# Attention: probabilities times values, one block per group or three parts in three slots

### What is the reference?

```python
    scores = jnp.einsum('bhqd,bhkd->bhqk', q, k) * scale
    causal = jnp.triu(jnp.full((s, s), -jnp.inf, dtype=scores.dtype), k=1)
    scores = scores + causal
    attn = jax.nn.softmax(scores, axis=-1)
    out = jnp.einsum('bhqk,bhkd->bhqd', attn, v)
```

### What was edited?

The product with the values is made in three parts: key tile 0 in slot 2, key tile 1 in slot 3, key tiles 2 and 3 in slot 4. The accumulation stays open in its bank from slot 2 to slot 4, with the scores of slots 3 and 4 between its parts. ScalarE's copy comes in slot 4, and the turned output in slot 6. The last group of the last batch, behind the loops, is still one block.

```diff
@@ -27,6 +27,7 @@
 UNITS = 5
 GROUP_UNITS = UNITS * GH // 2
 LEAD = GROUP_UNITS + 8
+VALUE_TILES = {2: (0,), 3: (1,), 4: (2, 3)}
 
 
 QUERY_ORDER = (5, 6, 7, 0, 1, 2, 3, 4, 8, 9)
@@ -208,9 +209,9 @@
         if ahead < NG or has_next:
             steps.append(("rowmax", ahead, unit))
         if g > 0 or has_prev:
-            if u == 2:
-                steps.append(("values", g - 1))
-            if u == 5:
+            if u in VALUE_TILES:
+                steps.append(("values", g - 1, VALUE_TILES[u]))
+            if u == 6:
                 steps.append(("turn_out", g - 1))
         if u == 2 * GROUP_UNITS - LEAD + 1 and (g + 1 < NG or has_next):
             steps.append(("shift", g + 1))
@@ -550,7 +551,7 @@
                             reached(act, o_psum, n * NG + (g - 1))
                         nc.scalar.activation(probs[g % 2][:, pair, unit, :], t_bank[u % 2][:], ACT.Exp,
                                              scale=SCALE).then_inc(exp_done, 1)
-                    elif what == "values":
+                    elif what == "values" and step[2][-1] == TT - 1:
                         copy_values(*batch_group(n, step[1]))
                     elif what == "shift":
                         shift_rows(*batch_group(n, step[1]))
@@ -807,15 +808,16 @@
                                             start=i == 0, stop=True, skip_group_check=True)
                 last.then_inc(t_psum, 1)
 
-            def values(m, par, g):
-
-                pe.wait_ge(causal, (m * NG + (g + 1)) * (GH // 2))
-                reached(pe, o_copied, m * NG + g)
-                if g == 0:
+            def values(m, par, g, tiles):
+
+                if tiles[0] == 0:
+                    pe.wait_ge(causal, (m * NG + (g + 1)) * (GH // 2))
+                    reached(pe, o_copied, m * NG + g)
+                if tiles[0] == 0 and g == 0:
                     for i in range(VP):
                         put_away(m, ("project_v", i))
                 where = {(j, kt): (u, col) for u in range(GROUP_UNITS) for j, kt, col in key_units(u)}
-                for kt in range(TT):
+                for kt in tiles:
                     for j in range(GH):
                         u, col = where[j, kt]
                         queries = (TT - kt) * P
@@ -823,7 +825,8 @@
                                                 v_ones[par][:, kt, (g * GH + j) // GQA, :],
                                                 probs[g % 2][:, u // UNITS, u % UNITS, col:col + queries],
                                                 start=kt == 0, stop=kt == TT - 1, skip_group_check=True)
-                last.then_inc(o_psum, 1)
+                if tiles[-1] == TT - 1:
+                    last.then_inc(o_psum, 1)
 
             def misc_free(used, shifts):
 
@@ -868,7 +871,8 @@
                         m, g = batch_group(n, step[1])
                         row_scores(m, par if step[1] < NG else 1 - par, g, step[2])
                     elif what == "values":
-                        values(*batch_group(n, step[1])[:1], par if step[1] >= 0 else 1 - par, step[1] % NG)
+                        values(*batch_group(n, step[1])[:1], par if step[1] >= 0 else 1 - par, step[1] % NG,
+                               step[2])
                     elif what == "turn_out":
                         turn_out(*batch_group(n, step[1]), used, shifts)
                         used += 1
@@ -897,7 +901,7 @@
                     shift_turn(0, step[1], 0, 0)
             over_batches(pe, body)
             used, shifts = misc_base(B), B * NG
-            values(B - 1, (B - 1) % 2, NG - 1)
+            values(B - 1, (B - 1) % 2, NG - 1, range(TT))
             turn_out(B - 1, NG - 1, used, shifts)
             for c in range(HC):
                 turn_attn(B - 1, c, used + 1 + c, shifts)
```

### What does the profiler show before the change?

One profiled execution on the slowest core, in us unless ns is written; L12 is line 12 of the kernel. 1 busy time (PEld: TensorE's weight loads), 2 busy tenths in 40 slices (PEclk: granted clock), 3 DMA queues, 4 the chain that ended last, 5 costly groups with the idle time before them and its releaser, 6 DMA issues. The chain is left out here.

```text
span 2157.0 us, 36380 instructions
## 1 busy us (share of the span) xinstructions
PE 1973.8 (92%) x11890; PEld 1412.4 (65%) x11890; DVE 1233.8 (57%) x3725; ACT 963.0 (45%) x1667; POOL 504.3 (23%) x644
## 2 busy tenths in 40 slices
PE   7999898997599997699989899769999999999998
PEld 4566555654488886455555555457888778778886
DVE  5677675773588988466766667345434334243332
ACT  4676565663333333266656566424233232332322
POOL 0222221222033333012211112112222222222222
PEclk9999999997799999789999999779999999999999
DMA  1010011000300101100000010032000000000000
GB/s 44 21 31 12 22 31 32 31 21 21 107 30 30 58 29 40 33 24 18 22 32 31 32 31 21 20 119 63 30 1 30 11 20 30 2 30 10 11 20 10
DMA packets 74954, 65.36 MB, mean 30 GB/s; under 512 B 11536, under 2 KB 73248, under 8 KB 74784
## 3 DMA queue, kind: packets, MB, share of 16 engines
q1 hardware_dynamic: 74784, 63.09, 9.2%
HBM read 45.76 MB, written 16.78 MB: 29 GB/s over the span
## 5 line engine op out<-in xcount | busy, mean ns | idle before, releaser
L636 DVE CUSTOM_DVE_ANT_0 a_masked<-a_s,key_mask 128x512 bf16<-128x512 f32 (+3 forms) x1024 | 460.3, 485 | 177.2 <-PE a_s L794 173.9
L551 ACT ACTIVATE a_probs<-a_t 128x512 f32<-128x512 f32 x640 | 365.1, 593 | 137.0 <-PE a_t L806 132.2
L458 POOL TENSOR_SCALAR_AFFINE_SELECT a_probs<-a_probs 128x256 f32<-128x256 f32 (+1 forms) x384 | 175.1, 489 | 803.1 <-ACT a_probs L551 803.1
L794 PE MATMUL a_s<-a_k_stack,a_q_stack 64*128 64x512 f32 (+3 forms) x1024 | 323.1, 384 | 11.2 <-DVE a_row_max L636 9.2
L806 PE MATMUL a_t<-a_q_stack,a_k_stack 64*128 64x512 f32 (+3 forms) x1024 | 301.1, 374 | 34.3 <-issue 23.6
L1421 POOL TENSOR_TENSOR f_hT_lo<-f_hidden,f_hT_hi 128x512 fp32r<-128x512 f32 x144 | 186.0, 1291 | 537.5 <-ACT f_hT_hi L1466 537.5
L806 PEld LDWEIGHTS a_t<-a_q_stack,a_k_stack 64*128 64x128 f32 x1024 | 166.1, 192 | 166.6 <-issue 114.5
L1555 DVE TENSOR_TENSOR f_silu<-f_silu,f_comb_bank 128x512 f32<-128x512 f32 x128 | 88.0, 688 | 320.7 <-PE f_comb_bank L1660 320.3
L1466 ACT ACTIVATE f_hT_hi<-f_hidden 128x512 fp32r<-128x512 f32 x144 | 91.1, 633 | 375.9 <-DVE f_hidden L1561 295.4
L794 PEld LDWEIGHTS a_s<-a_k_stack,a_q_stack 64*128 64x128 f32 x1024 | 168.4, 194 | 44.6 <-DVE a_row_max L636 25.7
L822 PE MATMUL a_o<-a_probs,a_v_ones 128*32 128x512 f32 (+3 forms) x2048 | 177.9, 495 | 4.3 <-POOL a_probs L458 4.3
(11 more groups left out here) (194 smaller groups left out, 3955.6 us busy)
## 6 DMA issues: line engine op xcount, KB each, us to landing
stream<-a_normed SPq DMA_DIRECT2D x16, 512.0 KB, 2.8
f_x_in<-stream SPq DMA_DIRECT2D x16, 512.0 KB, 4.2
f_x_res<-stream SPq DMA_DIRECT2D x16, 512.0 KB, 3.9
a_x_in<-_attn_hidden_states_dram SPq DMA_DIRECT2D x8, 512.0 KB, 4.6
a_q_stack<-a_shift SPq DMA_DIRECT2D x256, 2.0 KB, 1.7
a_x_res<-_attn_hidden_states_dram SPq DMA_DIRECT2D x8, 512.0 KB, 4.2
stream<-f_normed SPq DMA_DIRECT2D x8, 512.0 KB, 2.9
a_x_in<-stream SPq DMA_DIRECT2D x8, 512.0 KB, 4.9
```

The lines of the kernel that those rows point to most:

```text
L458: return nc.gpsimd.affine_select(out=blocks, in_=blocks, compare_op=ALU.is_ge, fill=0.0, base=0, pattern=[[0, count], [1, P]], channel_mul ...
L551: nc.scalar.activation(probs[g % 2][:, pair, unit, :], t_bank[u % 2][:], ACT.Exp, scale=SCALE).then_inc(exp_done, 1)
L636: last = nc.vector.tensor_tensor_reduce(masked[u % 2][:, col:col + keys], s_bank[u % 2][:, col:col + keys], k.key_mask[:, S - keys:], 1.0, ...
L794: last = nc.tensor.matmul(s_bank[u % 2][:, col:col + keys], q[:, qt * P:(qt + 1) * P], key[:, 0:keys], start=i == 0, stop=True, skip_group ...
```

### What were the times without the change?

| | |
|---|---|
| time, median of 3 runs | 2154.08 us (2153.17 to 2158.71) |
| span of the profiled execution | 2157.0 us |
| TensorE busy | 1973.8 us, 92% |
| VectorE busy | 1233.8 us, 57% |
| ScalarE busy | 963.0 us, 45% |
| GpSimd busy | 504.3 us, 23% |
| TensorE from 60 to 450 us (first attention) | 368.17 us busy |
| TensorE from 1060 to 1390 us (second attention) | 301.28 us busy |
| VectorE idle until row scores (L794) | 173.9 us |
| ScalarE idle until the values' product (L822) | 146.9 us |

### Faster or slower?

The kernel now needs 1.2% more time.

The changed kernel takes 2176.34 us (median of 4 runs, 2169.84 to 2184.8), the kernel before 2153.62 us (median of 4): 22.7 us more, a ratio of 1.0115 with a 95% interval of 1.008 to 1.0149.

What follows compares the result with a forecast made beforehand. The prediction took TensorE, executing in order and hardly ever waiting, to set the pace in both attention stages. It summed 2154 + 19 (switches) + 1 (turned output) - 3 (waits given back) = 2171 us, range 2156 to 2184.

Steps and rivals of the forecast that it cites:

- TensorE sets the pace, and the idleness of VectorE and ScalarE costs little: In both attention stages TensorE hardly ever waits; of 18.7 us of waits, 3 us were counted as given back.
- The further parts cost changes of form: In slots 3 and 4 of 63 loop groups, each part adds one to two switches: 126 x 0.15, 19 us.
- The turned output one slot later costs next to nothing: In slot 6, one slot before the misc bank is wanted: perhaps 0.3 us in 14 batches, 1 us counted.

### Why was the prediction right, and where its sum was wrong?

**TensorE sets the pace, and the idleness of VectorE and ScalarE costs little.** Right. Cutting the product into three parts fed both engines in between, and the idle time of ScalarE before its copy of the product fell from 146.9 to 21.3 us; TensorE's own waits for the exponentials and the row maxima fell from 18.7 to 14.2 us. The prediction had 3 us for this, it was 4.5 us.

**The further parts cost changes of form.** Right in its mechanism, not in its size. The sum had 126 parts at 0.15 us, 19 us. In the trace a further part costs 0.13 us, by the timeline and by batches at the full clock alike (57.5, 58.0, 58.6 us with one, two and three parts). But with the three parts and the turned output left in its old slot, the kernel took 2158.72 us instead of 2154.71 us, only 4 us more (6 us by the ratio), and 2.7 us of that kernel's time are a new wait for ScalarE's copy. With one block and three parts in the same later places, free of waits for VectorE, the parts cost 12.3 us (2153.92 against 2141.6 us), though a batch at the full clock took only 58.5 instead of 58.1 us. What goes with these prices is the mean granted clock: with the turned output in its old slot it was no lower with three parts (0.9424 against 0.9411), and the price was small; in the pair without waits it was 0.9359 against 0.9433. What in the parts lowers the clock in one schedule and not in the other is open.

**The turned output one slot later costs next to nothing.** This step failed: the prediction put the wait at about 0.3 us in 14 batches, 4 us at most, and counted 1 us. It was 1.43 us in six batches of the first attention, 0.81 us in its last and 0.26 us in six of the second, 13.4 us in all where there had been 1.6 us, and with one block and only the turned output moved the kernel took 2163.49 us instead of 2154.71 us, 8.8 us more. The reading that failed is that one slot is the same distance everywhere. Slot 6 of the first attention is one of those without a projection step, so that TensorE has only one pair of scores to make before it wants the result, where the kernel before had a projection of 1.6 us as well. VectorE's part did not change: in its own order a projection's low half (0.75 us) and a row maximum (0.55 us and more) stand ahead of the reciprocal, and its answer comes 2.4 us after the start of the turned output in both kernels. The mean clock was lower with the late turn too, 0.938 against 0.9411; that the wait lowered it is not shown.

**The main cause.** The measured loss, 22.7 us (17.3 us on the later occasion), is two costs side by side. The first is TensorE's wait of up to 1.43 us for VectorE at each batch's start in the first attention, brought by the turned output in slot 6 (8.8 us alone). The second is that of the further parts with their changes between the scores' form and the values' form (4 to 6 us alone, 12.3 us in a schedule without the wait). At the full clock the two nearly add up, 1.1 and 1.1 us alone, 2.0 us together in a batch. That the wait costs and not the slot is shown by the kernels in which the turns of the attention went to slots 8 and 9 and the dense products to 11 and 12, so that projection steps stood before them. With the turned output still in slot 6, three parts then took 2153.92 us and one block 2141.6 us, against 2155.75 us of the kernel before. This does not say that the parts are free: the three parts reach the time of the kernel before only because the new places gain 14.2 us, as with one block, and the parts cost 12.3 us of it.

The forecast of 2171 us came near by luck in part: the term of the parts was too large by some 13 us against what they cost alone (by 7 us against the schedule without waits), that of the turned output too small by some 8 us, and the two errors worked against each other.

### What carries over to other kernels?

Where one engine sets the pace in order, the question is not how long a block of its work starves the others, but whether it ever waits for them afterwards; if it does not, dividing the block adds changes of form and gives back little: here 4.5 us of waits. When a step moves by one slot, look at what the engine has left to do in that very slot, and at what the other engine has ahead of the answer in its own order: a slot without filling work turns the same distance into a wait. And a wait that is taken away in one place should be looked for in the next, as the first dense product showed.

### What did the runs show of the hardware?

A stay of TensorE in the 32-column form between scores of 64 rows cost about 0.13 us beyond its columns (2.56 us for three stays with the same columns that took 2.29 us in one). Among 27 runs of one kernel the time went with the mean granted clock, 2143.94 us at 0.947 to 2162.92 us at 0.937, which is as large as the effects studied; so batches at a clock of 1.00 were compared beside the medians. The mean clock alone does not tell the time of different kernels: the changed kernel took 2172.0 us at 0.9356, and the one with three parts and the later places 2153.92 us at 0.9359. In three schedules out of four the kernel with three parts had a lower mean clock than the one with one block in the same places (0.9356 against 0.938, 0.9318 against 0.940, 0.9359 against 0.9433; with the turned output in slot 5 it was 0.9424 against 0.9411). What lowers it was not isolated.
